# A gated recurrence in lockstep with attention: the step's tanh goes to a strip of PSUM, and one EF operation over pairs replaces two

## The chip, the cores and the metric

The kernel runs on one core of a Trainium2 chip. The metric is the device time of one execution in microseconds. The engines are PE (TensorE, matmuls and, as PEld, their weight loads), DVE (VectorE), ACT (ScalarE), POOL (GpSimd) and SP (SyncE), each with its own in-order queue; they wait for one another through semaphores.

## The reference, cut to what matters

The input is 4 sequences of 1024 tokens of width 128. The network adds four branches to it one after the other: a normalised two-layer gated recurrence with a gated cell behind it, a ternary linear layer, an attention block (a local window plus linear attention at five block levels, gated), and the ternary linear layer again. What bears on the change is the recurrence, for each of the two layers and each token:

```
ni = tanh(x @ Wi.T);  fi = x @ Wif.T
g  = sigmoid(h @ Whf.T + bhf + fi)
h  = h + g * (tanh(ni) - h)
```

Each token's h needs the h of the token before, so it is 1024 dependent steps for each layer.

## The kernel before

The tokens are cut into 32 chunks of 32 (TC). A chunk passes through a pipeline of stages, one stage a turn; there are 38 turns, and 34 of them scan. In turn i both layers run side by side: layer 1 on chunk i, layer 2 on chunk i - 2, so a step handles 8 columns (2 layers by 4 sequences), and there are 34 x 32 = 1088 steps. All other work of the turn, for chunks that are 3 to 6 turns old (front, proj, attn, tail), is written out by hand between the steps: in the program of each engine an `if t == ...` says behind which step t of the turn an operation stands. Turns 7 to 30 are a hardware loop of four turns a pass.

With g = sigmoid(z) = (1 + tanh(z/2)) / 2 and n = tanh(ni), the new state is (h + n)/2 + tanh(z/2) (n - h)/2. A step is therefore:

- PE (`scan_tensor`, L257): 4 matmuls of 32 output rows for each layer add h @ Whf.T to 8 columns of `Z[p]`, a PSUM bank that already holds the input part and the bias of the whole chunk. p alternates by turn. Behind it `keep_warm` (L266) issues 1 to 5 matmuls of zeros (the table `WARM`, at least 5 in the first three turns and 2 in the next four) into the unused columns of the other bank, `Z[1 - p]`.
- ACT (`scan_scalar`, L272): tanh(z/2) into every second element of `TH`, 128x8x2 in SBUF; the others stay 0.
- DVE (`scan_vector`, L290): one `tensor_tensor_scan` over the 8 pairs: state = TH * state + EF. The first element of a pair has TH = 0 and sets the state to EF[0] = (n - h)/2, the second gives tanh(z/2) * EF[0] + EF[1], with EF[1] = (n + h)/2: the new h, in `HH`.
- DVE (`halves`, L277 and L279): the two EF values of the next step from the new h and from `NH`, which holds n/2 for the 32 steps of the chunk.

`EF` has two buffers and so has `TH`. `NH` is made by ACT (`cand_scalar`, L397) in step 30 of the turn before, behind two tanh operations in steps 28 and 29.

Of the other work these lines matter below. POOL: `expand_queries` (L550, four multiplications of 128x512, called twice a turn) and `state_pool` (L713, eight additions a turn), all SBUF to SBUF. DVE: `norm_rms` (L338, behind step 14), `ln_apply` (L239, behind steps 12, 18 and 21), `output_residual` (L903, adds a PSUM tile to an SBUF tile), `mix_sum` (L893). PE: `level_scores` (L666). ACT: `cell_scalar` and `cell_scalar_2` (L422, L427, a tanh from PSUM and one from SBUF). A step of DVE, with what stands behind it in step 18, reads

```
scan_vector(v, i, p, ii, t)     # scan, then halves of the next step
...
if t == 18:
    ln_apply(v, e, "d", x3[:], ld[:], "t2")
```

Of the kernel before, what the change touches and what calls it, by code (L numbers as in the profile page):

```python
# [5 lines left out]
ALU = mybir.AluOpType  # L6
ACT = mybir.ActivationFunctionType
# [4 lines left out]
TC = 32  # L12
# [28 lines left out]
def build(nc, ins, out):  # L41
    with ExitStack() as ctx:
        def sb(name, shape):
            return ctx.enter_context(nc.sbuf_tensor(name, shape, F32))

        def ps(name, shape=(128, 512)):
            return ctx.enter_context(nc.psum_tensor(name, list(shape), F32))
# [7 lines left out]
        def S(name):  # L55
            if name not in sems:
                sems[name] = ctx.enter_context(nc.semaphore(name))
            return sems[name]
# [15 lines left out]
        GX = [sb(f"GX{p}", [128, 128]) for p in range(2)]  # L74
        HH = [sb(f"HH{p}", [128, TC + 1, 8, 2]) for p in range(2)]
        EF = [sb(f"EF{p}", [128, 8, 2]) for p in range(2)]
        TH = [sb(f"TH{p}", [128, 8, 2]) for p in range(2)]
        NH = [sb(f"NH{p}", [128, TC, 8]) for p in range(2)]
        TN = [sb(f"TN{p}", [128, TC, 8]) for p in range(2)]
        st = sb("st", [128, 6])  # L80
        sm = sb("sm", [128, 16])
# [24 lines left out]
        zeros = ctx.enter_context(nc.sbuf_tensor("zeros", [128, 256], mybir.dt.bfloat16))  # L106
# [14 lines left out]
        Z = [ps(f"Z{p}") for p in range(2)]  # L121
# [4 lines left out]
        PN, PT, PE_ = PB[:, 0:256], PB[:, 256:384], PB[:, 384:512]  # L126

        ident, ones = c_["ident"], c_["ones"]
        zv = [Z[p][:, 0:256].rearrange("p (t l b) -> p t l b", l=2, b=4) for p in range(2)]
        pnv = PN.rearrange("p (t l b) -> p t l b", l=2, b=4)  # L130

# [111 lines left out]
        def layers(i):  # L243

            return slice(0 if i < CHUNKS else 4, 8 if i >= LAG else 4)

        def scan_tensor(pe, i, p, ii, t):

            if ii or t:
                pe.wait_ge(S("h"), i * TC + t)  # L250
            else:
                pe.wait_ge(S("v_init"), 5)
            prev = HH[p][:, t, :, 1] if t else HH[1 - p][:, TC, :, 1]
            for lay in range(2):
                if layers(ii).start <= 4 * lay < layers(ii).stop:
                    for m in range(0, 128, 32):
                        mm = nc.tensor.matmul(Z[p][m:m + 32, 8 * t + 4 * lay:8 * t + 4 * lay + 4],  # L257
                                              w[f"r{lay + 1}"][:, m:m + 32], prev[:, 4 * lay:4 * lay + 4],
                                              start=False, stop=False, skip_group_check=True)
            mm.then_inc(S("z"), 1)  # L260

        def keep_warm(pe, p, n):


            for _ in range(n):
                nc.tensor.matmul(Z[1 - p][:, 256:512], zeros[:, 0:128], zeros[:], start=False,  # L266
                                 stop=False, skip_group_check=True)

        def scan_scalar(act, i, p, ii, t):
            cols = layers(ii)  # L270
            act.wait_ge(S("z"), i * TC + t + 1)
            nc.scalar.activation(TH[t % 2][:, cols, 1], Z[p][:, 8 * t + cols.start:8 * t + cols.stop],  # L272
                                 ACT.Tanh, scale=0.5).then_inc(S("th"), 1)

        def halves(v, n, hprev, nh, cols):

            v.scalar_tensor_tensor(out=EF[n % 2][:, cols, 0], in0=hprev[:, cols], scalar=-0.5, in1=nh[:, cols],  # L277
                                   op0=ALU.mult, op1=ALU.add)
            v.scalar_tensor_tensor(out=EF[n % 2][:, cols, 1], in0=hprev[:, cols], scalar=0.5, in1=nh[:, cols],  # L279
                                   op0=ALU.mult, op1=ALU.add).then_inc(S("ef"), 1)  # L280

        def scan_vector(v, i, p, ii, t):

            cols = layers(ii)
            flat = lambda a: a.rearrange("p a b -> p (a b)")
            v.wait_ge(S("th"), i * TC + t + 1)
            v.wait_ge(S("ef"), i * TC + t + 1)
            if t == 0 and ii >= LAG + 2:
                v.wait_ge(S("h2"), i - LAG - 1)
            v.tensor_tensor_scan(out=flat(HH[p][:, t + 1, cols, :]), data0=flat(TH[t % 2][:, cols, :]),  # L290
                                 data1=flat(EF[t % 2][:, cols, :]), initial=0.0, op0=ALU.mult,
                                 op1=ALU.add).then_inc(S("h"), 1)
            v.wait_ge(S("h"), i * TC + t + 1)
            if t < TC - 1:
                halves(v, t + 1, HH[p][:, t + 1, :, 1], NH[p][:, t + 1, :], cols)
            elif ii < SCAN_TURNS - 1:
                v.wait_ge(S("nh"), i + 2)
                halves(v, 0, HH[p][:, TC, :, 1], NH[1 - p][:, 0, :], layers(ii + 1))

# [26 lines left out]
        def norm_floor(v, c):  # L326
            v.wait_ge(S("n_v2"), c + 1)
            v.tensor_scalar(sm[:, 5:6], sm[:, 4:5], NORM_FLOOR, None, ALU.max).then_inc(S("n_mx"), 1)
# [26 lines left out]
        def norm_scalar(act, c):  # L355
            act.wait_ge(S("n_t"), c + 1)
            nc.scalar.copy(XNT[:, c, :], PT).then_inc(S("n_xt"), 1)
# [28 lines left out]
        def cand_scalar(act, j, jj, q, step):  # L386
            lo = layers(jj)
            if step == 0:
                act.wait_ge(S("pre_mm"), j + 1)
                nc.scalar.activation(TN[0][:, :, lo], PN.rearrange("p (t c) -> p t c", c=8)[:, :, lo],  # L390
                                     ACT.Tanh).then_inc(S("tn1"), 1)
            if step == 1:
                act.wait_ge(S("tn1"), j + 1)
                nc.scalar.activation(TN[1][:, :, lo], TN[0][:, :, lo], ACT.Tanh).then_inc(S("tn2"), 1)
            if step == 2:
                act.wait_ge(S("tn2"), j + 1)
                nc.scalar.mul(NH[q][:, :, lo], TN[1][:, :, lo], 0.5).then_inc(S("nh"), 1)  # L397


        def copy_states(g, i, c, p):  # L400
# [547 lines left out]
        def _(pe):  # L948
# [14 lines left out]
            def turn(i, m, ii):  # L963
# [4 lines left out]
                for t in range(TC):  # L968
                    if ii < SCAN_TURNS:
                        scan_tensor(pe, i, p, ii, t)  # L970
                        keep_warm(pe, p, max(WARM[t], 5) if ii < FRONT else max(WARM[t], 2) if ii < FIRST else WARM[t])
# [61 lines left out]

        @block.scalar
        def _(act):
            act.wait_ge(S("v_init"), 2)
            norm_scalar(act, 0)
            for n in range(3):
                cand_scalar(act, 0, 0, 0, n)
# [53 lines left out]

        @block.vector
        def _(v):
            for p in range(2):
                v.memset(TH[p][:], 0.0).then_inc(S("v_init"), 1)
            v.memset(zeros[:], 0.0).then_inc(S("zeros"), 1)
            v.wait_ge(S("consts"), 48)
            for p in range(2):  # L1100
# [8 lines left out]
            norm_epsilon(v, 0)  # L1109
            norm_apply(v, 0)  # L1110
            norm_floor(v, 0)
            v.wait_ge(S("v_init"), 5)
            norm_rms(v, 0)
            v.wait_ge(S("nh"), 1)
            halves(v, 0, HH[1][:, TC, :, 1], NH[0][:, 0, :], slice(0, 4))
            weights_vector(v)

# [229 lines left out]
```

## Time and profile before

| | |
|---|---|
| three timed runs | 1805.49 us median (1804.91 to 1811.07) |
| profiled execution, its own time (the span) | 1811.2 us |
| mean granted TensorE clock | 0.893 of full speed |
| PE busy | 1568.8 us, 87% |
| DVE busy | 1392.4 us, 77% |
| ACT busy | 663.6 us, 37% |
| POOL busy | 636.9 us, 35% |

Busy time counts an engine as busy while an instruction is open, also when the instruction stands still inside. Matmuls overlap, so PE's share is not that of a PE at its peak. PE's share holds the matmuls of zeros too (L266, 484.1 us). A DVE operation's time runs a little into the next one's where the next does not wait for it. The span is the time from the first to the last instruction of the profiled execution.

### The profile page before, as it was taken

To read this page: it belongs to the slowest core of one execution; us is meant where nothing else is said; L and a number is where in the kernel's file an instruction comes from. 1 tells how busy PE (TensorE), PEld (TensorE's weight loads), DVE (VectorE), ACT (ScalarE), POOL (GpSimd) and SP (SyncE) were. 2 spreads that over 40 slices of the span, in tenths; PEclk is the share of its full clock that TensorE was granted. 3 is DMA by queue.
4 is the path that set the end of the run, shared out by engine and by line. 5 is a ranking of instruction groups with operands and counts; after the bars stand their busy time and mean duration, and the time that the engine had idled before them with its cause. 6 is when DMAs were issued, how large, how long until landed. Compare 5 with 4: busy or idle time off the path is not lost.

```text
span 1811.2 us, 84477 instructions
## 1 busy us (share of the span) xinstructions
PE 1568.8 (87%) x34571; PEld 998.8 (55%) x34571; DVE 1392.4 (77%) x5167; ACT 663.6 (37%) x2698; POOL 636.9 (35%) x804
## 2 busy tenths in 40 slices
PE   1899988989988898899878889989888899989885
PEld 1575555555555555566545555555555555655543
DVE  3654577888878888788868888788888888888865
ACT  0122334444333443343334344333343443434351
POOL 0000244433324444233344443234444333333453
PEclk9897798899988888898989999788999999898896
DMA  4000000000000000000000000000000000000000
GB/s 102 2 3 2 3 3 4 5 4 5 5 5 5 5 5 4 5 5 5 4 6 5 5 4 5 6 4 5 5 5 6 3 5 5 5 4 4 4 4 5
DMA packets 11291, 12.38 MB, mean 7 GB/s; under 512 B 2306, under 2 KB 10626, under 8 KB 10756
## 3 DMA queue, kind: packets, MB, share of 16 engines
q1 hardware_dynamic: 10884, 6.72, 1.6%
q8 instruction: 284, 4.65, 1.1%
q14 instruction: 123, 1.01, 0.2%
HBM read 4.61 MB, written 2.10 MB: 4 GB/s over the span
## 4 chain that ended last, share of the span: by engine, by line
PE 55%; DVE 20%; issue 14%; ACT 9%; SPq 1%; DVEq 1%; DMA 1%; POOL 0%; POOLq 0%; ACTq 0%
PE Z L266 13%; PE Z L257 9%; DVE HH L290 5%; PE RG L655 5%; PE RG L666 5%; ACT VE L506 4%; PE OB L808 2%; PE FR L473 2%; PE OB L750 2%; PE FR L515 2%; DVE A L740 2%; DVE EF L279 2%; PE FR L499 2%; ACT TH L272 2%; ACT SR L791 1%
## 5 line engine op out<-in xcount | busy, mean ns | idle before, releaser
L272 ACT ACTIVATE TH<-Z 128x8 f32<-128x8 f32 (+1 forms) x1088 | 192.7, 177 | 1036.4 <-PE Z L257 1028.3
L290 DVE TENSOR_TENSOR_SCAN HH<-TH,EF 128x16 f32<-128x16 f32 (+1 forms) x1088 | 265.7, 244 | 317.6 <-ACT TH L272 311.6
L257 PEld LDWEIGHTS Z<-HH,W 128*32 128x32 f32 x16384 | 282.8, 117 | 401.1 <-DVE HH L290 246.8
L266 PE MATMUL Z<-zeros 128*128 128x256 bf16 x2439 | 484.1, 291 | 0.0
L257 PE MATMUL Z<-HH,W 128*32 128x4 f32 x16384 | 338.1, 180 | 79.1 <-DVE HH L290 61.5
L277 DVE SCALAR_TENSOR_TENSOR EF<-HH,NH 128x8 f32<-128x8 f32 (+1 forms) x1088 | 323.9, 298 | 42.6 <-ACT NH L397 5.4
L713 POOL TENSOR_TENSOR ST<-ST,DT 32x432 f32<-32x432 f32 (+1 forms) x256 | 240.5, 940 | 32.5 <-DVE DT L698 9.0
L266 PEld LDWEIGHTS Z<-zeros 128*128 128x128 bf16 x2439 | 189.8, 99 | 29.7
L666 PE MATMUL RG<-QG,KP 128*32 128x512 f32 x1280 | 201.6, 707 | 0.0
L279 DVE SCALAR_TENSOR_TENSOR EF<-HH,NH 128x8 f32<-128x8 f32 (+1 forms) x1088 | 178.0, 164 | 0.0
L315 POOL TENSOR_TENSOR sm<-sm,C 128x1 f32<-128x1 f32 x32 | 17.5, 548 | 421.2 <-DVE sm L311 421.2
L550 POOL TENSOR_TENSOR QG<-KP,C 128x512 f32<-128x512 f32 x128 | 131.3, 1054 | 66.7 <-DVE KP L539 66.7
L791 ACT ACTIVATE SR<-SR,nmx 128x96 f32<-128x96 f32 (+2 forms) x512 | 145.8, 360 | 15.4 <-DVE nmx L784 15.4
L405 POOL COPY h2s<-HH 128x128 f32<-128x128 f32 x32 | 12.5, 392 | 350.1 <-DVE HH L290 350.1
L550 POOL TENSOR_TENSOR QL<-qr,C 128x512 f32<-128x512 f32 x128 | 130.2, 1047 | 0.0
L740 DVE TENSOR_TENSOR A<-RG,C 128x512 f32<-128x512 f32 x160 | 109.7, 686 | 9.7 <-PE RG L666 9.6
L655 PE MATMUL RG<-QL,KL 128*32 128x512 f32 x744 | 107.8, 656 | 0.0
L750 PE MATMUL OB<-VE,A 128*32 128x36 f32 x5120 | 77.1, 203 | 14.9 <-DVE A L740 14.0
L506 ACT ACTIVATE VE<-FR,C 128x512 f32<-128x512 f32 x128 | 85.0, 725 | 3.8 <-PE FR L499 3.8
L750 PEld LDWEIGHTS OB<-VE,A 128*32 128x32 f32 x5120 | 58.7, 113 | 48.1 <-DVE A L740 30.7
L798 DVE STREAM_TRANSPOSE SL<-SR 128x512 f32<-128x512 f32 x93 | 64.7, 696 | 2.2 <-ACT SR L791 2.1
L730 PE MATMUL OB<-ST,KP 128*32 128x108 f32 (+1 forms) x1984 | 65.6, 249 | 0.0
(183 smaller groups left out, 2330.4 us busy)
## 6 DMA issues: line engine op xcount, KB each, us to landing
X<-in_x SPq DMA_DIRECT2D x4, 512.0 KB, 10.9
out<-x SPq DMA_DIRECT2D x128, 16.0 KB
W<-in_mats SPq DMA_DIRECT2D x1, 1856.0 KB, 9.6
C<-in_consts SPq DMA_DIRECT2D x1, 525.0 KB, 5.5
G<-in_gamma_rows SPq DMA_DIRECT2D x1, 64.0 KB, 8.1
ROWS<-in_rows SPq DMA_DIRECT2D x2, 3.5 KB
COLS<-in_cols SPq DMA_DIRECT2D x1, 6.0 KB, 6.6
```

The source lines that it names most:

```text
L257: mm = nc.tensor.matmul(Z[p][m:m + 32, 8 * t + 4 * lay:8 * t + 4 * lay + 4], w[f"r{lay + 1}"][:, m:m + 32], prev[:, 4 * lay:4 * lay + 4], ...
L266: nc.tensor.matmul(Z[1 - p][:, 256:512], zeros[:, 0:128], zeros[:], start=False, stop=False, skip_group_check=True)
L272: nc.scalar.activation(TH[t % 2][:, cols, 1], Z[p][:, 8 * t + cols.start:8 * t + cols.stop], ACT.Tanh, scale=0.5).then_inc(S("th"), 1)
L277: v.scalar_tensor_tensor(out=EF[n % 2][:, cols, 0], in0=hprev[:, cols], scalar=-0.5, in1=nh[:, cols], op0=ALU.mult, op1=ALU.add)
L279: v.scalar_tensor_tensor(out=EF[n % 2][:, cols, 1], in0=hprev[:, cols], scalar=0.5, in1=nh[:, cols], op0=ALU.mult, op1=ALU.add).then_inc(S ...
L290: v.tensor_tensor_scan(out=flat(HH[p][:, t + 1, cols, :]), data0=flat(TH[t % 2][:, cols, :]), data1=flat(EF[t % 2][:, cols, :]), initial=0 ...
L550: a = g.tensor_tensor(dst[:, b, :, :], src[:, TC * b:TC * b + TC].rearrange("p (o t) -> p o t", o=1) .broadcast_to([128, HEADS, TC]), c_[" ...
L655: m = nc.tensor.matmul(bank[TC * b:TC * b + TC, :], KL[(k - r) % 4][:, TC * b:TC * b + TC], QL[:, b, :, :].rearrange("p h t -> p (h t)"), ...
L666: m = nc.tensor.matmul(bank[TC * b:TC * b + TC, :], KP[p][:, 128 * l + 128 + TC * b:128 * l + 128 + TC * b + TC], QG[p][:, b, :, :].rearra ...
L713: g.tensor_tensor(blk, blk, DT[TC * i:TC * i + TC, lv, :], ALU.add).then_inc(S("st"), 1)
L750: m = nc.tensor.matmul(out_of(l)[TC * i:TC * i + TC, :, g, :], A[l % 2][:, HG * i + g, :], VE[k % 2][:, l, HG * i + g, :, :], start=l % 3 ...
L791: a = nc.scalar.activation(part, part, ACT.Exp, scale=DH ** -0.5, bias=nmx[:, h:h + 1])
```

## The change

`TH` leaves SBUF. Columns 480 to 511 of each bank `Z[p]` become two strips of 16, for even and odd steps, and ACT writes the tanh there, so the scan reads one operand from PSUM and one from SBUF. The tanh is taken with scale -0.5, so its sign is turned, and the pair is EF = (h/2 - n/2, h/2 + n/2): both elements are now 0.5 * h plus something, h read twice, and one operation writes both, given `NH` with -n/2 and +n/2 side by side. ACT makes `NH` with two multiplications in place of one. The zeros of the strips come from the first matmul into columns 256 to 511 of each bank, and the warming matmuls are cut from 256 to 224 columns so as to leave the strips alone. Two memsets of TH and the wait for them at ACT's start go.

```diff
-        TH = [sb(f"TH{p}", [128, 8, 2]) for p in range(2)]
-        NH = [sb(f"NH{p}", [128, TC, 8]) for p in range(2)]
+        NH = [sb(f"NH{p}", [128, TC, 8, 2]) for p in range(2)]
...
+        TH = [[Z[p][:, 480 + 16 * k:496 + 16 * k].rearrange("p (a b) -> p a b", b=2) for k in range(2)] for p in range(2)]
...
-                nc.tensor.matmul(Z[1 - p][:, 256:512], zeros[:, 0:128], zeros[:], start=False,
+                nc.tensor.matmul(Z[1 - p][:, 256:480], zeros[:, 0:128], zeros[:, 0:224], start=False,
...
-            nc.scalar.activation(TH[t % 2][:, cols, 1], Z[p][:, 8 * t + cols.start:8 * t + cols.stop],
-                                 ACT.Tanh, scale=0.5).then_inc(S("th"), 1)
+            nc.scalar.activation(TH[p][t % 2][:, cols, 1], Z[p][:, 8 * t + cols.start:8 * t + cols.stop],
+                                 ACT.Tanh, scale=-0.5).then_inc(S("th"), 1)
...
-            v.scalar_tensor_tensor(out=EF[n % 2][:, cols, 0], in0=hprev[:, cols], scalar=-0.5, in1=nh[:, cols],
-                                   op0=ALU.mult, op1=ALU.add)
-            v.scalar_tensor_tensor(out=EF[n % 2][:, cols, 1], in0=hprev[:, cols], scalar=0.5, in1=nh[:, cols],
-                                   op0=ALU.mult, op1=ALU.add).then_inc(S("ef"), 1)
+            k = cols.stop - cols.start
+            v.scalar_tensor_tensor(out=EF[n % 2][:, cols, :],
+                                   in0=hprev[:, cols].rearrange("p (c o) -> p c o", o=1).broadcast_to([128, k, 2]),
+                                   scalar=0.5, in1=nh[:, cols, :], op0=ALU.mult, op1=ALU.add).then_inc(S("ef"), 1)
...
-            v.tensor_tensor_scan(out=flat(HH[p][:, t + 1, cols, :]), data0=flat(TH[t % 2][:, cols, :]),
+            v.tensor_tensor_scan(out=flat(HH[p][:, t + 1, cols, :]), data0=flat(TH[p][t % 2][:, cols, :]),
...
-                nc.scalar.mul(NH[q][:, :, lo], TN[1][:, :, lo], 0.5).then_inc(S("nh"), 1)
+                nc.scalar.mul(NH[q][:, :, lo, 0], TN[1][:, :, lo], -0.5)
+                nc.scalar.mul(NH[q][:, :, lo, 1], TN[1][:, :, lo], 0.5).then_inc(S("nh"), 1)
...
-            act.wait_ge(S("v_init"), 2)
...
-            for p in range(2):
-                v.memset(TH[p][:], 0.0).then_inc(S("v_init"), 1)
```

## Rows read from the trace of the kernel before

**Rows 1.** The cores: span in us, mean granted TensorE clock.

```profile
core 0: 1811.2 us, clock 0.893
```

**Rows 2.** The page: the chain that ended last, shares of the span.

```profile
PE 55%; DVE 20%; issue 14%; ACT 9%; SPq 1%; DVEq 1%; DMA 1%; POOL 0%; POOLq 0%; ACTq 0%
PE Z L266 13%; PE Z L257 9%; DVE HH L290 5%; PE RG L655 5%; PE RG L666 5%; ACT VE L506 4%; PE OB L808 2%; PE FR L473 2%; PE OB L750 2%; PE FR L515 2%; DVE A L740 2%; DVE EF L279 2%; PE FR L499 2%; ACT TH L272 2%; ACT SR L791 1%
```

**Rows 3.** Waits: who waited for whom, us in total, times, longest.

```profile
DVE HH L290 <- ACT TH L272: 311.6, 484, 3.3
PEld Z L257 <- DVE HH L290: 246.8, 475, 20.1
...
PE Z L257 <- DVE HH L290: 61.5, 65, 19.8
```

**Rows 4.** Timeline of a free step: start us, us, engine line op.

```profile
1221.63 0.17 DVE L277 SCALAR_TENSOR_TENSOR EF<-HH,NH 128x8 f32<-128x8 f32 x1
...
1221.72 0.16 DVE L279 SCALAR_TENSOR_TENSOR EF<-HH,NH 128x8 f32<-128x8 f32 x1
...
1221.80 0.28 DVE L893 SCALAR_TENSOR_TENSOR mix<-m,GT 128x128 f32<-128x128 f32 x1
...
1222.14 0.18 ACT L272 ACTIVATE TH<-Z 128x8 f32<-128x8 f32 x1 [0.24 <-PE Z L257]
```

**Rows 5.** Windows: stretch, length; busy PE, PEld, DVE, ACT, POOL; clock. Then L290 alone.

```profile
1224.00:1247.00 23.00, 19.69 (x445) 12.25 (x448) 21.09 (x62) 10.34 (x44) 17.62 (x21) 0.83 0.02 6
...
1224.00:1247.00 23.00, 4.18 (x13) 0.83 0.02 6
```

**Rows 6.** Timeline of POOL and DVE in one of POOL's bursts.

```profile
1225.37 4.11 POOL L550 TENSOR_TENSOR QG<-KP,C 128x512 f32<-128x512 f32 x4 [1.36 <-DVE KP L539]
...
1225.59 0.89 DVE L277 SCALAR_TENSOR_TENSOR EF<-HH,NH 128x8 f32<-128x8 f32 x1
...
1226.47 0.28 DVE L903 TENSOR_TENSOR x<-PB,X 128x128 f32<-128x128 f32 x1
...
1227.19 0.32 DVE L290 TENSOR_TENSOR_SCAN HH<-TH,EF 128x16 f32<-128x16 f32 x1
...
1228.41 0.15 DVE L279 SCALAR_TENSOR_TENSOR EF<-HH,NH 128x8 f32<-128x8 f32 x1
1228.49 1.14 DVE L338 SCALAR_TENSOR_TENSOR xn<-xl,sm,G 128x128 f32<-128x128 f32 x1
```

**Rows 7.** DVE's groups (busy us, mean ns, idle before); the scan's min/median/max ns.

```profile
L290 DVE TENSOR_TENSOR_SCAN HH<-TH,EF 128x16 f32<-128x16 f32 (+1 forms) x1088 | 265.7, 244 | 317.6 <-ACT TH L272 311.6
...
L290 DVE TENSOR_TENSOR_SCAN HH<-TH,EF x1088: 127/191/1091, 54.0 to 1709.5; 128x16 f32<-128x16 f32 x160, 128x8 f32<-128x8 f32 x22
...
L239 DVE TENSOR_SCALAR ld<-x,ln_d 128x128 f32<-128x128 f32 x32 | 33.5, 1046 | 0.9 <-POOL ln_d L233 0.7
L338 DVE SCALAR_TENSOR_TENSOR xn<-xl,sm,G 128x128 f32<-128x128 f32 x32 | 32.4, 1014 | 0.7 <-POOL sm L332 0.7
```

**Rows 8.** ACT's groups: a tanh that reads SBUF (ct) and one that reads PSUM (FR).

```profile
L427 ACT ACTIVATE ct<-ct 128x128 f32<-128x128 f32 x32 | 9.7, 303 | 0.0
L422 ACT ACTIVATE ct<-FR 128x128 f32<-128x128 f32 x32 | 8.8, 274 | 3.3 <-PE FR L417 3.3
```

**Rows 9.** The warming matmuls: their group on the page; three in a row, timeline.

```profile
L266 PE MATMUL Z<-zeros 128*128 128x256 bf16 x2439 | 484.1, 291 | 0.0
...
902.42 0.50 PE L266 MATMUL Z<-zeros 128*128 128x256 bf16 x3
```

**Rows 10.** Timeline of ACT from step 30 to step 31.

```profile
1255.23 0.41 ACT L397 ACTIVATE NH<-TN 128x256 f32<-128x256 f32 x1
...
1256.62 0.18 ACT L272 ACTIVATE TH<-Z 128x8 f32<-128x8 f32 x1 [0.72 <-PE Z L257]
```

**Rows 11.** L666 in a stretch at full clock (1249.4 to 1293.6) and at half (1242.6 to 1249.2).

```profile
L666 PE MATMUL RG<-QG,KP 128*32 128x512 f32 x32 | 4.3, 605 | 0.0
...
L666 PE MATMUL RG<-QG,KP 128*32 128x512 f32 x8 | 1.9, 1062 | 0.0
```

More of the change, by code:

```diff
@@ L251, in scan_tensor @@
             else:
-                pe.wait_ge(S("v_init"), 5)
+                pe.wait_ge(S("v_init"), 3)
             prev = HH[p][:, t, :, 1] if t else HH[1 - p][:, TC, :, 1]
@@ L1111, in _ @@
             norm_floor(v, 0)
-            v.wait_ge(S("v_init"), 5)
+            v.wait_ge(S("v_init"), 3)
             norm_rms(v, 0)
```

## Prediction

> **What bounds the kernel now.** I read the span, the chain and the waits of the whole program first, then one stretch of a turn and the order of DVE in it. The profiled span is 1811.2 us at a mean granted TensorE clock of 0.893 [rows 1]; the median of the three timed runs is 1805.49 us, so the sum below is made against 1811.2 and 5.7 us are taken off at its end. The chain that ended last [rows 2] is spread: PE holds 55% of it, DVE 20%, "issue" 14%, ACT 9%. No engine bounds the kernel alone. What is common to all of it is the loop of the 1088 scan steps: PE multiplies the state, ACT takes the tanh, DVE runs the scan, and PE needs the scan's result again. In the queue of every engine other work stands between two steps, and whichever queue is late sets the step.
>
> The waits tell how often each is late [rows 3]. The scan waited for its tanh in 484 of 1088 steps; in the other 604 it started when DVE was done with other things, so there DVE's queue set it. PE waited for the scan's result in 475 + 65 = 540 steps, about half; in the rest PE was still at its own work when the state was ready. A step made shorter on DVE is thus passed on about every second time.
>
> Then one stretch of a turn, steps 12 to 24 [rows 5]. Here stand POOL's expansions of the queries and its state update: POOL is busy 17.62 of 23 us, DVE 21.09, and the granted clock falls to 0.83. The 13 scans in it are busy 4.18 us, 0.32 each, where the median of all is 191 ns [rows 7]. What happens there is shown by DVE's own order [rows 6]: POOL starts four multiplications of about 1.03 us each at 1225.37, and the EF operation of L277, which takes 0.17 us elsewhere [rows 4], starts at 1225.59 and takes 0.89 us, to just after the end of POOL's first (1226.40). The scan at 1227.19 takes 0.32 us, again to just after an end, and L338 takes 1.14. In the same burst L903, which reads one operand from PSUM and one from SBUF, takes its usual 0.28 us. So it is DVE operations with both tensors in SBUF that stand still until POOL's current operation ends. The scan is one of these now, because TH and EF both lie in SBUF.
>
> **The scan beside POOL.** With TH in PSUM the scan has the operands of L903: one PSUM, one SBUF. It should no longer stop. Scans are busy 265.7 us; 1088 at the median of 191 ns would be 207.8 us, so 57.9 us of them are standing still [rows 7], most of them in POOL's bursts: in the one turn above, 4.18 - 13 x 0.191 = 1.7 us, and there are some thirty such turns. A scan stands straight on the loop. It need not all come back: the EF operation behind the scan still reads HH and NH from SBUF and stops instead, and the next scan needs EF. That stop lies beside the matmul and the tanh of the next step: from EF's start at 1221.63 to the end of the next tanh at 1222.32 are 0.69 us in a free step [rows 4], so a stop of up to 1 us is mostly covered. Lower bound 0 (EF takes over every stop), upper bound 116 us (a stop saved lets EF use the gap between two POOL operations that the scan used, another 57.9). I take three quarters of 57.9: **43 us**.
>
> **One EF operation for two.** In a free stretch L277 starts at 1221.63, L279 at 1221.72, the next at 1221.80 [rows 4]: each holds DVE's queue for 0.08 us. The one that stays has 16 elements a partition in place of 8; 128 elements take 0.28 and 8 take 0.17, so an element costs about 0.9 ns and the eight more 0.007 us. Saved is 0.073 us in the 604 steps that DVE's queue sets, 44 us at most, passed on in about half: **22 us**. At a step where the scan waits for the tanh it is worth nothing.
>
> There is more behind it. In the blocked stretch L279 starts at 1228.41, before the POOL operation ends, and goes through in the same gap as L277; L338, 0.08 us behind it, misses the gap and stands still for another POOL operation [rows 6]. With one EF operation L338 stands where L279 stood, and so does L239 of steps 18 and 21. L338 and the L239 that writes ld have means of 1014 and 1046 ns, at 32 each [rows 7], against 0.28 for the free size: 0.73 and 0.77, together 48 us. Nothing to all 48 is possible; where EF was not stopped, the operation behind it will stop by itself. I take a fifth: **10 us**.
>
> **The tanh.** ACT writes the strip in PSUM. No operation of ACT writes PSUM in this trace. The nearest rows are the reading side: the same function on 128x128 takes 274 ns from PSUM and 303 from SBUF [rows 8]. Bounds are thus -29 and +29 ns for the write; I take -10, on the side of that row, in the 484 steps that wait for the tanh: **5 us** (14 gained to 14 lost). The scan's read of PSUM has L903 against L893, 0.28 both [rows 4, 6]: 0, with 5 us either way. The Trainium skill, "Perfetto Trace Analysis", section "Optimizing Scalar/DVE Operations", speaks against the move: an access costs DVE about 60 ns on SBUF and 125 ns on PSUM, and ScalarE 93 and 51. By that page 540 steps would lose 65 ns (35 us) and 484 gain 42 (20 us in place of 5), and the whole would come out near 1737 us; the trace does not agree for DVE, with L903 and L893 both at 0.28.
>
> **The warming matmuls** have 224 columns in place of 256. Three in a row take 0.50 us, one has a mean of 0.29 [rows 9], so each further one is 0.105 us and an eighth of it 13 ns; for 2439 that is 33 us of PE. The chain holds 13% of 1811.2 = 235 us of them [rows 2], an eighth is 29: bounds 0 and 29. In the opening turns, where there are five in a step, PE's queue sets the step: 3 turns of 32 steps with 5 give 480 x 13 ns = 6; I take **8 us**.
>
> **NH twice.** Two multiplications in place of one in step 30, each 0.41 us; ACT is then idle for 0.72 us before the next tanh [rows 10], which covers it. Without that cover it would be 30 turns at up to 0.3 us, 9 us. The two memsets and the wait at the start lie beside the first loads: 0.
>
> **Sum.** 43 + 22 + 10 + 5 + 8 = 88 us; 1811.2 - 88 = 1723, less 5.7 is **1717 us**, 4.9% below the median.
>
> **Rivals.**
> *PE's queue takes it back.* PE is 55% of the chain, and it may be that an earlier state only waits longer in front of PE. Then half of the stops and of EF's queue time is kept and nothing else: (57.9 + 44) / 2 = 51, or 1754 us. For it: PE waits for the state in only 540 steps. Against: in the blocked stretch the scan is late because of DVE, not PE.
> *The stop stays.* POOL blocks DVE whatever the scan reads. Then the 43 and the 10 fall out: 88 - 53 = 35, or 1770 us. Against it is L903 in the burst.
> *The strip in PSUM is dear.* The one difference between the two memories that the rows show is 29 ns [rows 8]. Set against the change on both sides it is 29 ns in the 540 steps that pass a scan on, 16 us, and 29 ns in the 484 that wait for the tanh, 14 us, and the tanh's 5 fall out: 88 - 35 = 53, or 1752 us. For it: no row shows a scan from PSUM or an ACT write to it, nor a stride there. Against: L903 and L893. By the Trainium skill's "Perfetto Trace Analysis", named above, only the DVE half of this would happen.
> *The clock falls (slower).* Warming matmuls exist to keep PE busy, and they lose an eighth. A mean of 0.893 means that 2 x (1 - 0.893) = 21% of the span, 388 us, is granted 1.2 in place of 2.4 GHz. There L666 takes 1062 ns against 605 [rows 11], so up to half of such time is lost. The gain of 88 us is eaten when 176 us more fall to half, that is, at a mean clock of about 0.84; at 0.80 (689 us of 1723 at half, 301 more) it is 1717 + 150 = 1867 us. For it: the clock is already lowest where PE stands idle, in the blocked stretch (0.83, [rows 5]). Against: these idle times are what the change shortens, and PE does nearly the same work in 5% less time. It may as well rise, which would add to the gain.
>
> **Chances.** The forecast 0.70, PE's queue 0.12, the strip dear 0.05, the stop stays 0.02, all of them faster: 0.89. The clock falls far 0.07, which is slower. The clock falls just so far that it eats the gain 0.04, which is within 0.5%, about 9 us, what a measurement of this kernel can tell from no change. The range has to take in 1752, 1754 and 1770, the times of the rivals that stay faster; downward the stops in full (58), the whole of EF's queue time (44), half of the 48 behind it (24), 14 for the tanh and 8 for warming make 148, or 1657. I give 1660 to 1775.
>
> **What would show it.** In the new profile the scan's maximum should be near its median, with no scan over 0.4 us, while EF still reaches 1 us; the mean of L338 should fall from 1014 ns; EF's one group should show 1088 instructions; those 13 steps should take less than 23 us, by some 2 us. Scans of 0.25 us at the median would show that PSUM is dear; a mean clock under 0.85 would show the last rival; waits of PE for HH falling far below 540 with a small gain would show that PE's queue took over. The prediction is wrong if scans still reach 1 us, or if the span stays above 1780.

## The result and the profile after

The changed kernel takes **1609.3 us** (median of four runs, 1602.31 to 1616.87) against 1808.28 us (1804.91 to 1814.26) for the kernel before in the same comparison: a ratio of 0.8903, 95% interval 0.8861 to 0.8944. That is 199 us or 11% less, in the direction forecast, but more than twice the 88 us of the forecast and well below its range of 1660 to 1775 us.

The cores view of the changed kernel, against [rows 1]:

```profile
core 0: 1612.1 us, clock 0.954
```

The page: busy time of each engine, and of the chain that ended last its shares by engine and by line, against [rows 2]:

```profile
PE 1441.3 (89%) x34571; PEld 970.1 (60%) x34571; DVE 1199.1 (74%) x4077; ACT 665.4 (41%) x2732; POOL 638.3 (40%) x804
...
PE 58%; DVE 17%; issue 14%; ACT 9%; DVEq 1%; SPq 1%; DMA 1%; POOL 0%; POOLq 0%
PE Z L266 13%; PE Z L257 10%; PE RG L656 6%; PE RG L667 5%; ACT VE L507 4%; PE OB L751 3%; DVE HH L290 3%; PE OB L809 2%; PE FR L516 2%; DVE A L741 2%; PE FR L500 2%; ACT SR L792 2%; PE FR L474 2%; ACT Z L272 2%; DVE lmx L780 1%
```

Two things stand out. DVE is busy 193 us less (1392.4 before), ACT and POOL are busy about as long as before; in the chain, L290 falls from 5% to 3%. And the clock, for which the forecast had no term, rose from 0.893 to 0.954: by the working of the forecast, 2 x (1 - clock) x span, the time at half speed fell from 388 to 2 x 0.046 x 1612.1 = 148 us.

The waits, against [rows 3]: the scan waited for its tanh in 458 steps (484 before), PE for the state in 449 + 52 = 501 (540 before).

```profile
DVE HH L290 <- ACT Z L272: 296.4, 458, 3.2
PEld Z L257 <- DVE HH L290: 187.0, 449, 20.2
...
PE Z L257 <- DVE HH L290: 31.1, 52, 19.7
```

DVE's groups (busy us, mean ns, idle before) and, for two of them, min/median/max ns, against [rows 7]:

```profile
L278 DVE SCALAR_TENSOR_TENSOR EF<-HH,NH 128x16 f32<-128x16 f32 (+1 forms) x1088 | 298.7, 275 | 42.0 <-ACT NH L398 4.8
L290 DVE TENSOR_TENSOR_SCAN HH<-Z,EF 128x16 f32<-128x16 f32 (+1 forms) x1088 | 197.1, 181 | 310.4 <-ACT Z L272 296.4
L239 DVE TENSOR_SCALAR ld<-x,ln_d 128x128 f32<-128x128 f32 x32 | 34.5, 1079 | 0.9 <-POOL ln_d L233 0.7
L338 DVE SCALAR_TENSOR_TENSOR xn<-xl,sm,G 128x128 f32<-128x128 f32 x32 | 33.2, 1038 | 0.7 <-POOL sm L332 0.7
...
L290 DVE TENSOR_TENSOR_SCAN HH<-Z,EF x1088: 127/190/193, 53.1 to 1512.6; 128x16 f32<-128x16 f32 x160, 128x8 f32<-128x8 f32 x22
L239 DVE TENSOR_SCALAR xb<-X,ln_b x32: 332/334/1215, 156.7 to 1534.9; 128x128 f32 x24, 128x128 f32<-128x128 f32 x8
```

No scan stands still any more: the slowest takes 193 ns, where it was 1091. L338 and ld (the `ln_apply` behind step 18) still stop as before. But another group lost its stops, the `ln_apply` behind step 21 that writes xb. In the kernel before these rows, which the forecast did not look at, read as follows (groups, then xb's min/median/max):

```profile
L277 DVE SCALAR_TENSOR_TENSOR EF<-HH,NH 128x8 f32<-128x8 f32 (+1 forms) x1088 | 323.9, 298 | 42.6 <-ACT NH L397 5.4
L279 DVE SCALAR_TENSOR_TENSOR EF<-HH,NH 128x8 f32<-128x8 f32 (+1 forms) x1088 | 178.0, 164 | 0.0
...
L239 DVE TENSOR_SCALAR xb<-X,ln_b x32: 333/1220/1226, 164.6 to 1731.8; 128x128 f32 x24, 128x128 f32<-128x128 f32 x8
```

xb's median went from 1220 to 334 ns. And EF, which the forecast saw taking over stops from the scan, lost some of its own: 323.9 to 298.7 us, though each one now writes twice the elements.

The stretch of steps 12 to 24 in the same turn, against [rows 5] (windows view: length; busy PE, PEld, DVE, ACT, POOL; clock; then L290 alone):

```profile
1090.50:1108.50 18.00, 15.99 (x445) 11.01 (x448) 16.09 (x49) 10.15 (x44) 14.65 (x17) 1.00 0.03 7
...
1090.50:1108.50 18.00, 2.26 (x13) 1.00 0.03 7
```

18 us in place of 23, with the same 445 matmuls, and at full clock where it was 0.83. The 13 scans became 1.92 us shorter (4.18 to 2.26), the stretch 5.0 us. (Both windows end inside step 24. From scan 12 to scan 25 it is 24.45 and 18.68 us in this turn, and 24.58 and 19.16 in the mean of turns 8 to 30.) Part of the other 3 us is the clock's, see below; where the rest comes from, DVE's own order shows. Steps 21 to 22 beside POOL's state additions, in the kernel before:

```profile
1239.09 0.54 DVE L290 TENSOR_TENSOR_SCAN HH<-TH,EF 128x16 f32<-128x16 f32 x1
1239.66 1.10 DVE L277 SCALAR_TENSOR_TENSOR EF<-HH,NH 128x8 f32<-128x8 f32 x1
1240.69 0.15 DVE L279 SCALAR_TENSOR_TENSOR EF<-HH,NH 128x8 f32<-128x8 f32 x1
1240.77 1.22 DVE L239 TENSOR_SCALAR xb<-X,ln_b 128x128 f32 x1
...
1242.61 0.52 DVE L290 TENSOR_TENSOR_SCAN HH<-TH,EF 128x16 f32<-128x16 f32 x1
```

and in the changed kernel:

```profile
1103.41 0.19 DVE L290 TENSOR_TENSOR_SCAN HH<-Z,EF 128x16 f32<-128x16 f32 x1
1103.64 1.11 DVE L278 SCALAR_TENSOR_TENSOR EF<-HH,NH 128x16 f32<-128x16 f32 x1
1104.67 0.33 DVE L239 TENSOR_SCALAR xb<-X,ln_b 128x128 f32 x1
...
1105.62 0.17 DVE L290 TENSOR_TENSOR_SCAN HH<-Z,EF 128x16 f32<-128x16 f32 x1
```

Before, three groups of a step stood still one after the other: the scan, the EF pair (the second of it passes behind the first) and xb. Now only EF does, and xb, which starts 0.08 us before EF's recorded end, passes. By the recorded starts, POOL's next addition begins 0.11 us behind xb's start in every turn from 8 to 30; in the kernel before it begins 0.05 us behind it in the 18 of these 23 turns in which xb stops, and over 1 us behind it in the other five. The difference, 0.07 us, is about the queue time of the second EF operation. From scan to scan it is 2.21 us in place of 3.52.

In the burst of POOL's multiplications, [rows 6], the changed kernel reads:

```profile
1092.08 0.79 DVE L278 SCALAR_TENSOR_TENSOR EF<-HH,NH 128x16 f32<-128x16 f32 x1
...
1093.51 0.17 DVE L290 TENSOR_TENSOR_SCAN HH<-Z,EF 128x16 f32<-128x16 f32 x1
1093.71 0.18 DVE L278 SCALAR_TENSOR_TENSOR EF<-HH,NH 128x16 f32<-128x16 f32 x1
1093.83 1.17 DVE L338 SCALAR_TENSOR_TENSOR xn<-xl,sm,G 128x128 f32<-128x128 f32 x1
```

The scan passes freely. The second EF happens to meet no stop, so L338 has none to pass with, and stops by itself.

### The profile page after: what moved, and what is told of

Its sections match the earlier page's. It is cut to its first block, busy times and chain, and to the rows that moved or that the text cites. A ratio compares the mean times of both kernels' runs of the same rounds, so it can differ in the third digit from the quotient of the medians.

```text
span 1612.1 us, 83420 instructions
## 1 busy us (share of the span) xinstructions
PE 1441.3 (89%) x34571; PEld 970.1 (60%) x34571; DVE 1199.1 (74%) x4077; ACT 665.4 (41%) x2732; POOL 638.3 (40%) x804
## 4 chain that ended last, share of the span: by engine, by line
PE 58%; DVE 17%; issue 14%; ACT 9%; DVEq 1%; SPq 1%; DMA 1%; POOL 0%; POOLq 0%
PE Z L266 13%; PE Z L257 10%; PE RG L656 6%; PE RG L667 5%; ACT VE L507 4%; PE OB L751 3%; DVE HH L290 3%; PE OB L809 2%; PE FR L516 2%; DVE A L741 2%; PE FR L500 2%; ACT SR L792 2%; PE FR L474 2%; ACT Z L272 2%; DVE lmx L780 1%
## 5 line engine op out<-in xcount | busy, mean ns | idle before, releaser
L272 ACT ACTIVATE Z<-Z 128x8 f32<-128x8 f32 (+1 forms) x1088 | 177.4, 163 | 840.6 <-PE Z L257 837.6
L266 PE MATMUL Z<-zeros 128*128 128x224 bf16 x2439 | 436.4, 271 | 0.0
L290 DVE TENSOR_TENSOR_SCAN HH<-Z,EF 128x16 f32<-128x16 f32 (+1 forms) x1088 | 197.1, 181 | 310.4 <-ACT Z L272 296.4
L257 PE MATMUL Z<-HH,W 128*32 128x4 f32 x16384 | 329.6, 177 | 48.1 <-DVE HH L290 31.1
L278 DVE SCALAR_TENSOR_TENSOR EF<-HH,NH 128x16 f32<-128x16 f32 (+1 forms) x1088 | 298.7, 275 | 42.0 <-ACT NH L398 4.8
L667 PE MATMUL RG<-QG,KP 128*32 128x512 f32 x1280 | 179.4, 633 | 0.0
L233 POOL TENSOR_TENSOR ln_a<-ln_a,C 128x1 f32<-128x1 f32 x32 | 17.6, 549 | 122.3 <-DVE ln_a L229 122.3
```

Of the source, the lines that this page charges most:

```text
L266: nc.tensor.matmul(Z[1 - p][:, 256:480], zeros[:, 0:128], zeros[:, 0:224], start=False, stop=False, skip_group_check=True)
L272: nc.scalar.activation(TH[p][t % 2][:, cols, 1], Z[p][:, 8 * t + cols.start:8 * t + cols.stop], ACT.Tanh, scale=-0.5).then_inc(S("th"), 1)
L278: v.scalar_tensor_tensor(out=EF[n % 2][:, cols, :], in0=hprev[:, cols].rearrange("p (c o) -> p c o", o=1).broadcast_to([128, k, 2]), scala ...
L667: m = nc.tensor.matmul(bank[TC * b:TC * b + TC, :], KP[p][:, 128 * l + 128 + TC * b:128 * l + 128 + TC * b + TC], QG[p][:, b, :, :].rearra ...
```

## The experiments

Each is compared with the kernel before on the same chip; us are medians, with the ratio's 95% interval.

### The parts one at a time

The kernel before with the narrow warming matmuls alone:

```diff
-                nc.tensor.matmul(Z[1 - p][:, 256:512], zeros[:, 0:128], zeros[:], start=False,
+                nc.tensor.matmul(Z[1 - p][:, 256:480], zeros[:, 0:128], zeros[:, 0:224], start=False,
```

> The kernel before with one edit: the warming matmuls have 224 columns. Theory A (the scan's stop beside POOL is gone, and the clock, which used to fall behind these stops, stays up): this edit alone gives the term of the prediction, 8 us, so 1800 us against 1808, at a mean clock of 0.89. Theory B (PE's queue was the bound and the warming columns were what held it): 1780 us or less. Rival (the narrower matmuls cost clock): over 1815 us at a clock under 0.88.

1800.53 us, 0.9965 (0.9945 to 0.9984): 7 us less, as theory A had it, at a clock of 0.883 in the profiled run.

The strip with the narrow matmuls, and the two EF operations as they were:

```diff
-        TH = [sb(f"TH{p}", [128, 8, 2]) for p in range(2)]
+        TH = [[Z[p][:, 480 + 16 * k:496 + 16 * k].rearrange("p (a b) -> p a b", b=2) for k in range(2)] for p in range(2)]
...
-            v.tensor_tensor_scan(out=flat(HH[p][:, t + 1, cols, :]), data0=flat(TH[t % 2][:, cols, :]),
+            v.tensor_tensor_scan(out=flat(HH[p][:, t + 1, cols, :]), data0=flat(TH[p][t % 2][:, cols, :]),
...
```

> The strip in PSUM and the 224 columns, but two EF operations as before and one NH. Theory A: the strip carries most of the gain of 199 us; with the clock up, 1670 to 1700 us, scans at most 0.2 us long, mean clock 0.93 or more. Theory C (DVE's queue time and the place behind EF carry it): 1745 us or more, about the 43 + 8 + 5 us of the prediction's terms, with the clock at 0.90.

1717.83 us, 0.9509 (0.9473 to 0.9545), clock 0.909: between the two expectations. Against the run of the narrow matmuls it is 83 us less. DVE is busy 1309.5 us, 80 us less than in that run (1389.7): what DVE no longer stands still comes back as time nearly one for one, some of it through the clock, which rose from 0.883 to 0.909. Its DVE groups:

```profile
L277 DVE SCALAR_TENSOR_TENSOR EF<-HH,NH 128x8 f32<-128x8 f32 (+1 forms) x1088 | 282.0, 259 | 41.7 <-ACT NH L397 4.6
L279 DVE SCALAR_TENSOR_TENSOR EF<-HH,NH 128x8 f32<-128x8 f32 (+1 forms) x1088 | 201.3, 185 | 0.0
L290 DVE TENSOR_TENSOR_SCAN HH<-Z,EF 128x16 f32<-128x16 f32 (+1 forms) x1088 | 196.3, 180 | 311.2 <-ACT Z L272 306.5
...
L239 DVE TENSOR_SCALAR xb<-X,ln_b 128x128 f32 (+1 forms) x32 | 37.2, 1162 | 2.0 <-POOL ln_b L233 2.0
L338 DVE SCALAR_TENSOR_TENSOR xn<-xl,sm,G 128x128 f32<-128x128 f32 x32 | 34.2, 1067 | 0.7 <-POOL sm L332 0.7
```

The scan is as free as in the changed kernel (its longest takes 192 ns), and EF did not take over its stops: the two EF operations together are busy 483.3 us, 500.9 in the run of the narrow matmuls. The Trainium skill, "SBUF — State Buffer", section "Who interferes with whom", says that a DVE instruction with at most one SBUF input, outside the modes of DVE that use two ports, does not contend with GpSimd; for the scan, which now reads one, the trace agrees. xb and ld read one tensor from SBUF too, and they stop; whether they run in such a mode no run here shows. And the operation behind the EF pair, xb or L338, still stops on its own.

The pair alone: one EF operation, NH side by side, narrow matmuls, and the tanh still in SBUF:

```diff
-            v.scalar_tensor_tensor(out=EF[n % 2][:, cols, 0], in0=hprev[:, cols], scalar=-0.5, in1=nh[:, cols],
-                                   op0=ALU.mult, op1=ALU.add)
-            v.scalar_tensor_tensor(out=EF[n % 2][:, cols, 1], in0=hprev[:, cols], scalar=0.5, in1=nh[:, cols],
-                                   op0=ALU.mult, op1=ALU.add).then_inc(S("ef"), 1)
+            k = cols.stop - cols.start
+            v.scalar_tensor_tensor(out=EF[n % 2][:, cols, :],
+                                   in0=hprev[:, cols].rearrange("p (c o) -> p c o", o=1).broadcast_to([128, k, 2]),
+                                   scalar=0.5, in1=nh[:, cols, :], op0=ALU.mult, op1=ALU.add).then_inc(S("ef"), 1)
...
```

> One EF operation over pairs and the 224 columns, but TH in SBUF as before, with the tanh's sign turned. Theory A: scans still stop beside POOL (up to 1.09 us) and the gain is small: 32 us of the prediction's terms and 8 for the columns, some 1760 us, clock 0.90. Theory C: 1680 us or less.

1767.48 us, 0.9788 (0.9751 to 0.9825), clock 0.898: 33 us less than the narrow matmuls alone. Its groups:

```profile
L278 DVE SCALAR_TENSOR_TENSOR EF<-HH,NH 128x16 f32<-128x16 f32 (+1 forms) x1088 | 340.5, 313 | 42.7 <-ACT NH L398 5.5
L290 DVE TENSOR_TENSOR_SCAN HH<-TH,EF 128x16 f32<-128x16 f32 (+1 forms) x1088 | 301.6, 277 | 324.2 <-ACT TH L272 309.1
...
L239 DVE TENSOR_SCALAR xb<-X,ln_b 128x128 f32 (+1 forms) x32 | 13.2, 412 | 2.0 <-POOL ln_b L233 2.0
L338 DVE SCALAR_TENSOR_TENSOR xn<-xl,sm,G 128x128 f32<-128x128 f32 x32 | 12.6, 395 | 0.7 <-POOL sm L332 0.7
```

xb falls from 1027 to 412 ns, and it does pass behind EF as in the changed kernel. L338 falls from 1014 to 395 for another reason, which one turn's steps 13 and 14 show:

```profile
838.42 4.07 POOL L551 TENSOR_TENSOR QG<-KP,C 128x512 f32<-128x512 f32 x4 [1.31 <-DVE KP L540]
...
838.48 1.03 DVE L290 TENSOR_TENSOR_SCAN HH<-TH,EF 128x16 f32<-128x16 f32 x1
...
841.55 0.96 DVE L278 SCALAR_TENSOR_TENSOR EF<-HH,NH 128x16 f32<-128x16 f32 x1
842.44 0.34 DVE L338 SCALAR_TENSOR_TENSOR xn<-xl,sm,G 128x128 f32<-128x128 f32 x1
```

POOL's four multiplications are over at 842.49, and its next operation starts about 2.1 us behind L338 in every turn from 8 to 30: L338 meets nothing. The burst is over by then because the scan of step 13, which starts just behind POOL's first multiplication where it started just ahead of it before, now stops too (a mean of 1.03 us in these turns, 0.19 before). So what step 14 gains, step 13 loses.

So the parts give 7, 83 and 33 us, and the whole gives 199: **76 us appear only with both**. Where, is seen from step to step. The distance from one scan's start to the next, worked out from the recorded starts (mean over turns 8 to 30, us):

| steps | before | strip alone | pair alone | both |
|---|---|---|---|---|
| 13 | 1.83 | 1.79 | 2.66 | 1.69 |
| 14 | 2.57 | 2.57 | 1.76 | 1.62 |
| 15 | 1.14 | 1.13 | 1.13 | 1.42 |
| 18 | 2.79 | 1.90 | 2.82 | 1.83 |
| 21 | 3.34 | 2.93 | 2.64 | 2.12 |
| 22 | 2.11 | 1.58 | 2.31 | 1.27 |
| 24 | 2.30 | 2.29 | 2.26 | 1.67 |
| 13 to 25 together | 25.09 | 22.29 | 24.23 | 19.16 |
| the other 19 | 26.90 | 26.84 | 26.38 | 26.42 |

All but 0.5 us of the 6.4 us gained in a turn lie in steps 13 to 25, where POOL works. Steps 13 to 15 together take about 5.5 us before, with the strip and with the pair, and 4.7 with both: neither part gains there alone. At step 18 the strip does nearly all by itself, and at step 21 the two gains (0.41 and 0.70) nearly add up to that of both (1.22). What comes only with both lies in steps 13 to 15 (about 0.8 of 2.2 us a turn) and in steps 22 and 24 (about 0.5 each). A reading that fits step 21: each DVE group that stops costs the step one more end of a POOL operation, and before there are up to three such groups, with one part undone two, with both one.

Step 24 is another matter: there it is the clock. Between its state matmuls and those of step 25 stand eight of L666, 1062 ns each at half speed and 605 at full [rows 11]. Step 24 in the windows view, in turn 24 of the kernel before, turn 18 of the strip alone, and turns 16 and 24 of the changed kernel (columns as above):

```profile
1246.06:1248.42 2.36, 2.36 (x27) 1.03 (x27) 0.75 (x3) 0.78 (x3) 0.46 (x1) 0.50 0.09 21
...
877.54:879.88 2.34, 2.34 (x27) 1.01 (x27) 1.00 (x4) 0.78 (x3) 1.65 (x3) 0.50 0.06 14
...
741.89:744.23 2.34, 2.34 (x27) 1.01 (x27) 0.37 (x3) 0.79 (x3) 2.11 (x4) 0.52 0.07 14
1107.84:1109.14 1.30, 1.30 (x26) 0.64 (x19) 0.45 (x3) 0.72 (x3) 1.23 (x2) 1.00 0.08 15
```

PE is busy throughout all four, and at half speed (a clock of 0.50 to 0.52) the step takes the same time in each kernel. Over turns 8 to 30 it takes over 2.1 us in 22 of 23 turns before, in 22 with the strip alone and in 21 with the pair alone, but in only 8 in the changed kernel; there it takes 1.27 to 1.36 in 14. So step 24 gets shorter only with both because only then is the clock up in most turns.

### POOL's long operations taken out

In both kernels POOL's expansions and state additions are cut to a small piece; the work that is left out is named in the expectation, so these two do not compute the network's output. POOL clears the expansions' buffers once at the start.

```diff
-                a = g.tensor_tensor(dst[:, b, :, :], src[:, TC * b:TC * b + TC].rearrange("p (o t) -> p o t", o=1)
...
+                a = g.tensor_tensor(dst[:, b, 0:1, :], src[:, TC * b:TC * b + TC].rearrange("p (o t) -> p o t", o=1),
...
-                g.tensor_tensor(blk, blk, DT[TC * i:TC * i + TC, lv, :], ALU.add).then_inc(S("st"), 1)
+                g.tensor_tensor(blk, blk, DT[TC * i:TC * i + TC, lv, 0:8], ALU.add).then_inc(S("st"), 1)
```

> The kernel before with POOL's expansions cut to 1 head of 16 and the state update to 8 of 144 elements a level, so nearly all of POOL's long operations are left out. Theory A: it shows the ceiling of what POOL's stops cost, clock included: 1560 to 1620 us at a clock of 0.95, at or under the changed kernel. Theory D (POOL's stops are a side matter, the gain came from shorter operations in the loop): 1720 us or more.

> The changed kernel with POOL's expansions cut to 1 head of 16 and the state update to 8 of 144 elements a level. Theory A: the EF stops that stay are mostly covered, so little is left: 1560 to 1600 us against 1609. Rival (EF's stops still hold the loop): 1540 us or less.

On the kernel before 1550.61 us, 0.8584 (0.8542 to 0.8625), clock 0.961; on the changed one 1519.56 us, 0.8414 (0.8375 to 0.8454), clock 0.963, below the 1540 of the rival: the stops that stay do still hold the loop. Scan and EF of the first:

```profile
L290 DVE TENSOR_TENSOR_SCAN HH<-TH,EF 128x16 f32<-128x16 f32 (+1 forms) x1088 | 201.3, 185 | 319.9 <-ACT TH L272 311.2
L277 DVE SCALAR_TENSOR_TENSOR EF<-HH,NH 128x8 f32<-128x8 f32 (+1 forms) x1088 | 186.4, 171 | 42.4 <-ACT NH L397 5.3
```

and of the second:

```profile
L290 DVE TENSOR_TENSOR_SCAN HH<-Z,EF 128x16 f32<-128x16 f32 (+1 forms) x1088 | 199.5, 183 | 350.1 <-ACT Z L272 333.9
L278 DVE SCALAR_TENSOR_TENSOR EF<-HH,NH 128x16 f32<-128x16 f32 (+1 forms) x1088 | 194.3, 179 | 42.1 <-ACT NH L398 5.0
```

Without POOL's long operations the change is worth only 31 us. These operations cost the kernel before about 257 us (1807 - 1550) and the changed one 90 (1609 - 1519), so 167 of the 199 us are a cost of POOL's that went away. It is not that others wait for POOL's results: POOL has 0% of the chain both before and after. The groups give how long DVE stands still, as the difference to the same row without the long operations. Before: scan 265.7 - 201.3 = 64 us, EF 323.9 - 186.4 = 138, and xb, ld and L338 about 22 each: 268. After: EF 298.7 - 194.3 = 104, ld and L338 23 each, scan and xb nothing: 151. So beside 268 us of standing still stand 257 us of cost in the kernel before, nearly one for one, and 90 beside 151 in the changed one. The rise of the clock is in these costs too (0.893 to 0.961 on the kernel before), so the stops alone cost somewhat less than one for one. The cover that the forecast counted on shows clearly only in the second. The change took away 117 us of standing still and 167 us of cost; that the clock makes up the difference is likely, by step 24, but no run shows it for the whole.

### The clock

Is the higher clock a cause or a consequence? Two kernels add warming matmuls at the ends of the long steps (35 a turn to the kernel before, by the first FILL, and 10 to the changed one, by the second):

```diff
+        FILL = {15: 9, 16: 2, 19: 10, 20: 1, 22: 11, 23: 2}
+        FILL = {16: 4, 19: 4, 22: 2}
...
+                    if attn and ii < SCAN_TURNS:
+                        keep_warm(pe, p, FILL.get(t, 0))
```

> The kernel before, with 35 more warming matmuls a turn at the ends of steps 15, 16, 19, 20, 22 and 23, where PE stands idle (5.6 us a turn in all); DVE and POOL are untouched, so all stops stay. Theory A (the clock is worth about half of the gain, up to half of the 240 us of half-speed time that went): 1720 to 1750 us at a clock of 0.94. Rival (the clock only follows, the work at half speed is not on the path): 1800 us or more although the clock is at 0.94.

1870.0 us, 1.0348 (1.0299 to 1.0396), clock 0.924.

> The changed kernel, with 10 more warming matmuls a turn at the ends of steps 16, 19 and 22, where its PE is still idle by 1.5 us a turn. Theory A: the clock goes from 0.954 to 0.97 and the time down by 5 to 20 us, to about 1595. Rival: the matmuls stand in front of work and it is 1615 to 1640 us.

1631.55 us, 0.9049 (0.9014 to 0.9083) against 0.8903 for the changed kernel; clock 0.962. Both clocks rose and both kernels became slower, by 63 and 22 us, so neither total tells what the clock is worth: the matmuls stood in the way of PE's own. In the first, step 19 grew from 1.76 to 2.72 us and step 22 from 2.11 to 3.83, worked out as above, while step 24, now at full speed in every turn from 8 to 30, fell from 2.30 to 1.37.

The other way round, the 24 warming matmuls of steps 13 to 24 are left out of the later turns. The second line of the edit takes the floor of two a step from turns 5 and 6, so that the cut reaches them; there other steps lose a matmul as well:

```diff
-        WARM = [1, 1, 1, 1, 1, 1, 1, 2, 1, 1, 3, 2, 1, 3, 1, 3, 3, 1, 1, 2, 3, 3, 1, 2, 1, 1, 3, 1, 2, 4, 4, 5]
+        WARM = [1, 1, 1, 1, 1, 1, 1, 2, 1, 1, 3, 2, 1, 0, 0, 0, 0, 0, 0, 0, 0, 0, 0, 0, 0, 1, 3, 1, 2, 4, 4, 5]
...
-                        keep_warm(pe, p, max(WARM[t], 5) if ii < FRONT else max(WARM[t], 2) if ii < FIRST else WARM[t])
+                        keep_warm(pe, p, max(WARM[t], 5) if ii < FRONT else max(WARM[t], 2) if ii < ATTN else WARM[t])
```

> The changed kernel without the warming matmuls of steps 13 to 24 (24 a turn, 2.3 us of PE a turn). Theory A: the clock falls behind POOL's bursts again, to about 0.89, and the time is 1640 to 1690 us in spite of less work on PE. Rival (the clock does not matter there): the time falls to 1560 to 1600 us.

> The kernel before without the warming matmuls of steps 13 to 24, the same cut as in the run on the changed kernel (which went from 0.954 to 0.894 and from 1609 to 1646 us). Theory A (the clock is worth tens of microseconds wherever it falls, and before it had already fallen there): the clock falls a little, to 0.86 to 0.88, and the time stays within 15 us of 1808. Rival (it is not the clock but the PE queue's order that cost the 36 us there): 1840 us or more here too with the clock where it was.

The changed kernel then takes 1645.61 us, 0.9108 (0.9079 to 0.9137), the kernel before 1816.42 us, 1.0063 (1.0042 to 1.0085). The cores views of the two, first the changed kernel's:

```profile
core 0: 1644.6 us, clock 0.894
```

then that of the kernel before with the same cut:

```profile
core 0: 1819.0 us, clock 0.829
```

The first is the one that tells most: at the mean clock of the kernel before, 0.894, the change still gives 1807 - 1646 = 162 us. Its steps 13 to 25 take 19.97 us, worked out as in the table, against 25.09 before and 19.16 in the changed kernel. Most of the gain does not need the clock. The rest, 36 us, came with 349 - 148 = 201 us more at half speed; on the kernel before, 12 us came with 2 x 0.171 x 1819.0 - 388 = 234 us more. By these two prices the 240 us that the change took from half speed are worth 12 to 43 us. Both kernels also save PE the 24 matmuls, so the true price may be higher, and the 162 us may be somewhat too much.

A price without that flaw comes from single steps. Step 25 goes by the clock like step 24: in the kernel before it takes 1.28 us in the turns that have it at full speed and 2.36 in those at half. In the changed kernel the two became shorter by 0.63 and 0.51 us in the mean of turns 8 to 30: 26 us in these 23 turns. That much of the 199 us came through the clock in these two steps; for the others it was not taken apart.

### Fewer warming matmuls

In the changed kernel PE is 58% of the chain. On the changed kernel, the 17 warming matmuls of steps 0 to 12 left out of the later turns:

```diff
+        WARM = [0, 0, 0, 0, 0, 0, 0, 0, 0, 0, 0, 0, 0, 3, 1, 3, 3, 1, 1, 2, 3, 3, 1, 2, 1, 1, 3, 1, 2, 4, 4, 5]
```

> The changed kernel without the warming matmuls of steps 0 to 12 in turns 7 and later (17 a turn, 1.6 us of PE). Theory A: PE is dense there (idle 0.2 us a turn over these steps), the clock stays at 0.95 and the time falls by 10 to 40 us, to about 1585. Rival (the clock falls in these steps as well): 1620 us or more at a clock under 0.93.

**1589.29 us**, 0.8796 (0.8741 to 0.8852), runs from 1580.57 to 1595.18: below every run of the changed kernel, 20 us by the medians, at a clock of 0.956. Of the kernels here that do the whole work, this is the fastest.

The same for steps 25 to 31, 9 matmuls in place of 20:

```diff
+        WARM = [1, 1, 1, 1, 1, 1, 1, 2, 1, 1, 3, 2, 1, 3, 1, 3, 3, 1, 1, 2, 3, 3, 1, 2, 1, 0, 1, 0, 1, 2, 2, 3]
```

> The changed kernel with 9 in place of 20 warming matmuls in steps 25 to 31 of turns 7 and later. Theory A: PE's queue sets these steps, so up to 1 us a turn goes, 1580 to 1600 us, if the clock stays at 0.95. Rival: the clock falls behind the loop's steps 28 to 31, where PE is idle 1 us a turn: 1620 us or more.

1616.97 us, 0.8965 (0.892 to 0.901), clock 0.950. The interval overlaps that of the changed kernel: no difference shown, either way, and the gain of theory A did not come.

The cut of steps 0 to 12 on the kernel before:

> The kernel before with the 17 warming matmuls of steps 0 to 12 left out of each later turn, the edit that brought the changed kernel from 1609 to 1589 us. Theory A: the edit is worth something only because the state now comes earlier to a PE that is the later of the two in more steps; in the kernel before, where the other steps of the turn were the long ones, steps 0 to 12 are nevertheless nearly the same in both kernels, so whatever these matmuls hold up there they hold up in both. That makes the gain independent of the change: about 20 us here too, 1780 to 1795. Theory B: the matmuls of steps 0 to 12 only bring the clock up for the steps behind them, and in the kernel before, with 390 us at half speed, leaving them out costs more clock than it frees of PE: no gain or a loss, 1805 or more, with a clock of 0.88 or less.

1797.2 us, 0.9931 (0.9908 to 0.9954), clock 0.898 in the profiled run and 0.889 to 0.891 in the other five, where the kernel before has 0.893 to 0.905. The clock fell a little, and the gain of 12 us all the same speaks against the second theory. It is somewhat less than the 20 of the changed kernel and just short of the first theory's range. These matmuls hold up both kernels, and at least part of the gain has nothing to do with the change.

## Why the prediction was right in direction and short by half

**Mechanism: right for the scan.** The scan stands still beside POOL's operations while both its tensors lie in SBUF, and stops doing so once TH is in PSUM. The mark named for it, a maximum near the median, is there: 193 ns against 190. The strip alone shows the same, so it is the strip that does this. As a rule for all of DVE, "both tensors in SBUF" is too narrow: ld and xb read one tensor and stop as well (1046 and 1027 ns before).

**"The warming matmuls", "One EF operation for two", "The tanh": right in size, the second partly by luck.** The narrow matmuls gave 7 us where 8 was said. The pair gave 33 where 22 + 10 was said, but not from what was said: L338 became free only because the scan of step 13 stopped in its place, which gained nothing, and 0.70 us a turn came at step 21, where xb passed. EF's 0.007 us for eight more elements fits 179 - 171 = 8 ns. ACT's L272 has a mean of 163 ns to PSUM against 177 to SBUF, so 14 ns are gained where 10 was taken. With POOL's long operations out, the change gave 31 us, where 22 + 5 + 8 = 35 was said. The rivals "PE's queue takes it back", "the stop stays" and "the strip in PSUM is dear" are all above 1750 and fall. The scan from PSUM has a median of 190 ns against 191. The Trainium skill's "Perfetto Trace Analysis", section "Optimizing Scalar/DVE Operations", had led to 1737 us with a dearer DVE access to PSUM; the trace shows none on this scan. For ACT the page has the right sign, but its figures make 42 ns, not 14.

**Two steps failed, "The scan beside POOL", with its 43 us, and the "Sum".** Of the 111 us that the forecast was short, the first is 35 and the second 76. Three quarters of 57.9 us rested on two assumptions. The first, that EF takes over the scan's stops: with the strip alone EF was busy 18 us less, and in the changed kernel EF's stops went down from 138 to 104 us. The second, that a stop of EF is mostly covered by the next matmul and tanh: with the strip alone DVE was busy 80 us less and the kernel 83 us faster, the clock's share in it. The strip gave 83 us where 43 + 5 were said, within the bound of 116 that the forecast itself had, but outside what its range made of it.

**"More behind it" had the right size and the wrong place.** It named L338 and the L239 that writes ld. In the changed kernel both stop as before (1038 and 1079 ns), and it is xb that passes, which the forecast mentioned (steps 18 and 21) and did not price. In the pair alone L338 met no stop either, but as POOL's burst was over: which operation passes depends on where POOL stands when it comes.

**The "Sum" lacked two terms.** It added the parts, but they are not additive: 76 us come only with both, in steps 13 to 15 through stops that one part alone only moves, in step 24 through the clock. And the clock was weighed only as a danger. That it "may as well rise" stood there without a number; it rose to 0.954 and is worth at least 26 us, by steps 24 and 25 (12 to 43 us by the two runs without the 24 matmuls). The two overlap: part of the 76 us is the clock's. The point that fewer stops let PE stand idle less was already in the text against that rival, and should have carried a share of the range's lower end.

Those 13 steps became shorter by 5.4 us in the mean, where "some 2" was said, and the mean of L338 rose to 1038 ns, where it was to fall from 1014.

**What stays open.** Of the 167 us that POOL no longer costs, how much is the clock and how much is stops is known only within those bounds: every run that changed the clock also changed PE's work. Why the parts gain more together than apart is shown at step 24 (the clock), read from the timeline at steps 13 to 15, and open at step 22; no run adds or takes away one stop at a time.

## What to carry to other kernels

Where DVE and POOL both work in SBUF, look for DVE operations whose maximum is far above their median, and price stops in a dependent loop nearly in full unless a wait on that path shows a cover. Count the groups that stop one after another in a step, not their times alone: removing one can free the operation behind it, or only move the stop to a step beside it, and two edits that each remove one can give more together than apart. When a change takes idle time from PE, give the clock a term with both signs, and afterwards try the warming work again with less of it.

## What the hardware showed that was not expected

A few hundredths of a microsecond decide whether an operation behind a stopped one stops as well. xb started 0.11 us ahead of POOL's next addition and passed in the changed kernel (median 334 ns, 1220 before). In the strip alone, third in line behind two EF operations, it started 0.05 us ahead and stopped (mean 1162 ns). ld, in the changed kernel mostly behind an EF that stopped, started within 0.01 us of POOL's next multiplication and stopped (median 1132 ns).

ACT writing eight elements into PSUM took 163 ns, into SBUF 177.

More warming matmuls raised the clock (0.893 to 0.924, 0.954 to 0.962) and lost time both times, 63 and 22 us; leaving out 17 a turn where they stood in PE's way gained 20 us and left the clock where it was, 0.956 against 0.954.
